# One-hot blocks as the stationary operand of an embedding look-up, with norms per group

**Trace summary.** How to read it: one execution, slowest core, us unless ns; L and a number is a source line. 1 busy time by engine, 2 the same in 40 slices (tenths; PEclk the granted TensorE clock), 3 DMA queues, 4 the chain that set the end, 5 groups by cost and what they waited for, 6 DMA issues and landing times.

```text
span 231.0 us, 5040 instructions
## 1 busy us (share of the span) xinstructions
PE 206.6 (89%) x1786; PEld 106.4 (46%) x1786; DVE 164.4 (71%) x448; ACT 143.2 (62%) x262; POOL 81.8 (35%) x190
## 2 busy tenths in 40 slices
PE   7799989658897698999998979899799999999995
PEld 7545547535455264646464636342243242332324
DVE  5688799668875566696685494849849848965663
ACT  2578771264766268767677855677766876657660
POOL 5407055007441663637389818449200000000000
PEclk9999999599999979999999999999999999999999
DMA  1380000000000000000000000015457155345402
GB/s 18 93 133 3 1 3 3 0 0 3 0 3 0 4 0 3 0 3 1 3 0 3 6 0 3 0 42 206 130 168 211 40 162 147 103 136 147 134 0 45
DMA packets 14712, 11.29 MB, mean 49 GB/s; under 512 B 9294, under 2 KB 10586, under 8 KB 14682
## 3 DMA queue, kind: packets, MB, share of 16 engines
q1 hardware_dynamic: 14302, 10.94, 17.5%
q10 hardware_dynamic: 386, 0.04, 0.1%
HBM read 9.80 MB, written 1.18 MB: 48 GB/s over the span
## 4 chain that ended last, share of the span: by engine, by line
PE 59%; DVE 22%; ACT 7%; issue 7%; POOL 4%; ACTq 0%; DVEq 0%; POOLq 0%
PE bank L1484 8%; PE bank L1379 7%; PE bank L1343 6%; PE bank L1331 4%; PE bank L1275 4%; DVE gy L882 4%; PE bank L1317 3%; PE bank L1351 3%; PE bank L1294 3%; PE bank L1208 3%; PE bank L1493 2%; PE bank L1230 2%; PE bank L1217 2%; PE bank L1177 2%; PE bank L1266 2%
## 5 line engine op out<-in xcount | busy, mean ns | idle before, releaser
L1141 ACT ACTIVATE hid<-bank,b_f,down 128x512 f32<-128x512 f32 x64 | 46.6, 772 | 18.9 <-PE bank L1379 18.9
L1484 PE MATMUL bank<-hid,w 128*64 128x512 f32 x128 | 34.5, 617 | 0.2 <-ACT hid L1141 0.2
L882 DVE SCALAR_TENSOR_TENSOR gy<-bank,b_f,gateb 128x512 f32<-128x512 f32 x32 | 23.7, 747 | 15.3 <-PE bank L1484 15.3
L719 DVE TENSOR_TENSOR ql<-bank,qh 128x512 f16<-128x512 f32 x32 | 21.8, 688 | 15.9 <-ACT qh L1032 15.9
L681 DVE TENSOR_TENSOR om<-bank,causal 128x512 f32<-128x512 f32 x32 | 20.5, 683 | 6.1 <-PE bank L1294 6.0
L1038 ACT ACTIVATE aT<-bank,down 128x512 f32<-128x512 f32 x32 | 20.2, 684 | 7.0 <-PE bank L1331 7.0
L1379 PE MATMUL bank<-xT,w_hi 128*128 128x512 f16 x64 | 24.5, 383 | 0.0
L1379 PE MATMUL bank<-xT,w_lo 128*128 128x512 f16 x64 | 24.3, 379 | 0.0
L1032 ACT ACTIVATE qh<-bank 128x512 f16<-128x512 f32 x32 | 19.0, 597 | 8.5 <-PE bank L1275 8.5
L1294 PE MATMUL bank<-qh,sTm 64*64 64x256 f16 x128 | 13.5, 273 | 7.5 <-DVE ql L719 2.9
L1331 PE MATMUL bank<-om,s 64*64 64x256 f32 x256 | 17.5, 389 | 0.0
(11 more groups left out here) (232 smaller groups left out, 460.6 us busy)
## 6 DMA issues: line engine op xcount, KB each, us to landing
gateb<-gate_d SPq DMA_DIRECT2D x64, 128.0 KB, 3.0
out_dram<-res SPq DMA_DIRECT2D x8, 128.0 KB, 1.9
w_raw<-in_L_ffn_W_dram SPq DMA_DIRECT2D x2, 256.0 KB
q_raw<-in_L_attn_Q_dram SPq DMA_DIRECT2D x2, 128.0 KB, 3.8
w<-in_L_ffn_W_dram SPq DMA_DIRECT2D x1, 256.0 KB
e_raw<-in_L_attn_E_dram SPq DMA_DIRECT2D x1, 128.0 KB
gate_d<-gT SPq DMA_DIRECT2D x4, 32.0 KB, 1.8
hid<-in_itok_BS_dram SPq DMA_DIRECT2D x5, 16.0 KB
```

The source lines that it names most:

```text
L719: dve.tensor_tensor(ql[:, u, n, :], q_bank(g, n)[:, :], qh[:, u, n, :], ALU.subtract).then_inc(q_used, 1)
L882: dve.scalar_tensor_tensor(out=gy[:, u, k, :], in0=bank[3 + k][:, :], scalar=b2_f[:, k:k + 1], in1=gateb[:, u, k, :], op0=ALU.add, op1=ALU ...
L1141: act.activation(hid[:, e, :], bank[e % 2][:, :], ACT.Gelu, bias=b1_f[:, e:e + 1], scale=down[:, 1:2]).then_inc(hid_ready, 1)
L1484: mm = pe.matmul(bank[3 + k][o:o + D, :], w2[:, 2 * k + par, :], hid[:, 2 * k + par, :], start=True, stop=True)
```

**Old kernel.**

- time, median of 3: 233.85 us (233.77 to 234.34)
- the profiled execution's own time: 232.75 us
- its span in the profile: 231.0 us
- TensorE matmul busy: 206.6 us (89%)
- VectorE busy: 164.4 us (71%)
- ScalarE busy: 143.2 us (62%)
- GpSimd busy: 81.8 us (35%)

**Task.**

```python
combined = jnp.concatenate([E_et[event_type], E_fc[fault_class], E_sc[syscall_class],
                            E_of[opcode_family], E_tt[transition_type], E_rc[result_class]], axis=-1)  # 6 x 16
z = ternary_linear(combined, W, b)          # 96 -> 64, W rounded to -1, 0, 1 times its mean size
h = layer_norm(z, gamma, beta)
h = h + attention(_layernorm(h), Q, E)      # 8 heads, mask is lower triangular
h = h + experts(_layernorm(h))              # 2 of 8 experts per token
```

**Modification.** In `look_up` a one-hot block of 128 tokens is now stationary and the three table parts (192 columns) are streamed. z comes out with tokens on the partitions, as three parts that VectorE adds by a reduction out of PSUM (`z_sum`); `fold_z` and the copies zT and z are gone. Two of the four one-hot blocks are made by one instruction. Means and variances come from VectorE's aggregation of the statistics, for each group; the square roots of groups 0 to 2 (embedding) and 0 and 1 (h) stand in the look-up loop, the others in the attention loop. GpSimd no longer computes variances, but now all embedding norms, and converts all indices. The last look-up stands behind the first `turn`, and the folding of the biases behind the first `project` of attention. The maximum of Q goes over the partitions through TensorE in place of a GpSimd reduction. The index loads come first in their queue, in shorter pieces.

```diff
-            def look_up(g, u):
-                pe.wait_ge(hot_ready, (g + 1) * NC)
-                wait(pe, zT_read, g)
-                for c in range(NC):
-                    pe.matmul(bank[4 + u][:, :], tab[:, c, 0:2, :].rearrange("p k d -> p (k d)"), hot[:, u, c, :],
-                              start=(c == 0), stop=False)
-                for c in range(NC):
-                    o = c % 2 * D
-                    mm = pe.matmul(bank[4 + u][o:o + D, :], tab[:, c, 2, :], hot[:, u, c, :],
-                                   start=False, stop=(c >= NC - 2))
-                mm.then_inc(zt_done, 1)
-            def fold_z(g, u):
...
+            def look_up(g):
+                u = g % 2
+                if g > 1:
+                    pe.wait_ge(z_summed, 2 * (g - 1))
+                pe.wait_ge(hot_ready, (g + 1) * 3)
                 for t in range(TG):
...
+                    o = bank[4 + 2 * u + t // 2][:, t % 2 * 3 * D:(t % 2 + 1) * 3 * D]
+                    for c in range(NC):
+                        mm = pe.matmul(o, hot[:, u, c, t * P:(t + 1) * P], tab[:, c, :, :].rearrange("p k d -> p (k d)"),
+                                       start=(c == 0), stop=(c == NC - 1))
                 mm.then_inc(z_done, 1)
...
+            def z_sum(g):
+                dve.wait_ge(z_done, g + 1)
+                for b in range(2):
+                    src = bank[4 + 2 * (g % 2) + b][:, 0:6 * D].rearrange("p (t k d) -> p t d k", t=2, k=3)
+                    dve.tensor_reduce(z[:, g * TG + 2 * b:g * TG + 2 * b + 2, :], src, AX.X,
+                                      ALU.add).then_inc(z_summed, 1)
...
             def z_moments(g):
-                dve.wait_ge(z_read, g + 2)
+                dve.wait_ge(z_summed, 2 * g + 2)
                 for t in range(TG):
                     tt = bass.ds(g * TG + t, 1)
                     dve.bn_stats(row(stats[:, tt, :]), row(z[:, tt, :])).then_inc(z_stats, 1)
+                dve.wait_ge(z_stats, (g + 1) * TG)
+                for t in range(TG):
+                    tt = bass.ds(g * TG + t, 1)
+                    dve.bn_aggr(row(mv1[:, tt, :]), row(stats[:, tt, :])).then_inc(z_var, 1)
```

VectorE's order after (the two first groups of one-hot blocks and the maximum of Q stand before it):

```diff
+            one_hots(2)
+            z_sum(0)
+            z_moments(0)
...
+            one_hots(3)
+            z_deviation(0)
+            z_sum(1)
+            z_moments(1)
+            one_hots(4)
+            z_deviation(1)
...
+            z_sum(2)
+            z_moments(2)
+            one_hots(5)
+            z_sum(3)
+            z_deviation(2)
             scales(0, 1)
+            h_moments(0)
+            one_hots(6)
+            z_sum(4)
+            deviation(0)
+            h_moments(1)
+            one_hots(7)
+            z_sum(5)
+            deviation(1)
...
+            s_lower(0)
+            z_sum(6)
```

ScalarE's order after, and TensorE's between the look-up loop and attention:

```diff
+            copies(1)
+            copies(2)
+            z_root(0)
+            copies(3)
+            z_root(1)
+            copies(4)
+            z_root(2)
+            copies(5)
             act.wait_ge(scale_ready, 1)
...
+            deviation(0)
+            copies(6)
+            deviation(1)
+            copies(7)
```

```diff
-            stay_warm(4)
-            fold_beta()
             turn(0)
+            pe.wait_ge(copied, NG * 3)
+            moment(0, 0)
+            look_up(NG - 1)
             pe.wait_ge(q_ready, 1)
-            fold_z(NG - 1, 1)
             for n in range(HP):
+                if n == 2:
+                    pe.wait_ge(z_summed, 2 * (NG - 1))
                 project(0, 0, n)
             turn(1)
-            pe.wait_ge(z_read, NG + 1)
-            moment(0, 0)
             attend(0, 0, first=True)
```

More of the change, by code:

```diff
@@ L242, in q_bank @@
         def q_bank(g, n):
-            return bank[(3, 4, 7, 5)[n]] if isinstance(g, int) and g == 0 else bank[(4, 7)[n % 2]]
+            return bank[(3, 2, 4, 5)[n]] if isinstance(g, int) and g == 0 else bank[(4, 7)[n % 2]]
         def tiles(g):
@@ L259, in _ @@
         def _(sp):
+            for n, a in enumerate(idx):
+                sp.dma_start(idx_i[n:n + 1, :, 0:XR],
+                             a.rearrange("(o a b) s -> o a (b s)", o=1, a=16)).then_inc(s_idx, 16)
             sp.wait_ge(emb_zero, 1)
-            for n in range(3, 6):
+            for n in (4, 5):
                 load_table(sp, n)
-            for n, a in enumerate(idx):
-                sp.dma_start(idx_i[n:n + 1, :], a.rearrange("(a b) s -> a (b s)", a=1)).then_inc(s_idx, 16)
             sp.dma_start(q_raw[0:D, :, :], Q.rearrange("h i j -> i h j")).then_inc(s_q, 16)
@@ L341, in _, with convert @@
             pool.sem_inc(s_sel, 1)
+            pool.wait_ge(s_idx, 96)
+            pool.wait_ge(idx_zero, 1)
+            def convert(a, b):
+                pool.tensor_copy(idx_b[0:6, a * GC:b * GC].rearrange("p (a x) -> p a x", x=XR),
+                                 idx_i[:, 2 * a:2 * b, 0:XR]).then_inc(idx_ready, 1)
+            convert(0, 1)
+            convert(1, 2)
+            convert(2, 4)
+            link(pool.tensor_copy(ident16[:, :], ident[:, :]))
+            convert(4, 6)
+            convert(6, 8)
             link(pool.memset(fold[:, :], 0.0))
@@ L379, in embed_norm @@
             def embed_norm(g):
-                lc = Steps(pool, pool_h, (g - 1) * LN1, LN1)
-                wait(pool, h_ready, g - 1)
-                lc.done(pool.tensor_tensor(hn[:, :, :], z[:, g * TG:(g + 1) * TG, :], over(mean1, g), ALU.subtract))
+                lc = Steps(pool, pool_h, g * LN1, LN1)
+                pool.wait_ge(ln1_ready, g + 1)
+                wait(pool, h_ready, g)
+                lc.done(pool.tensor_tensor(hn[:, :, :], z[:, g * TG:(g + 1) * TG, :], over(mv1[:, :, 0], g), ALU.subtract))
                 lc.settle()
@@ L535, in _, with one_hot @@
             link(dve.tensor_copy(row_id[:, :], row_i[:, :]))
-            dve.wait_ge(pe_tab, 1)
+            def one_hot(g, c):
+                u = g % 2
+                wait(dve, z_done, g - 1)
+                if c == 0:
+                    dve.wait_ge(spread, g * NC + 1)
+                    dve.tensor_scalar(hot[:, u, 0, :], bank[0][:, :], row_id[:, 0:1], None, ALU.is_equal).then_inc(hot_ready, 1)
+                elif c == 3:
+                    dve.wait_ge(copied, g * 3 + 1)
+                    dve.tensor_scalar(hot[:, u, 3, :], idx_c[:, u, 3, :], row_id[:, 0:1], None,
+                                      ALU.is_equal).then_inc(hot_ready, 1)
+                else:
+                    dve.wait_ge(copied, g * 3 + 3)
+                    dve.tensor_scalar(hot[:, u, 1:3, :], idx_c[:, u, 1:3, :], row_id[:, 1:2], None,
+                                      ALU.is_equal).then_inc(hot_ready, 1)
@@ new lines, in one_hots @@
+            def one_hots(g):
+                for c in (0, 3, 1):
+                    one_hot(g, c)
+            def z_sum(g):
[4 more added lines that the diff above has]
+                                      ALU.add).then_inc(z_summed, 1)
+            dve.wait_ge(tab_hi, 1)
@@ L543, in _ @@
             dve.tensor_tensor(tab[:, :, 2, :], tab_f[:, :, :], tab[:, :, 1, :], ALU.subtract).then_inc(tab_ready, 1)
-            def one_hot(g, u):
-                for c in range(NC):
[L548 to L554, removed]
+            one_hot(0, 3)
@@ L647, in _, with deviation, s_lower @@
-            one_hot(NG - 1, 1)
+                dve.wait_ge(h_stats, (g + 1) * TG)
+                for t in range(TG):
+                    tt = bass.ds(g * TG + t, 1)
+                    dve.bn_aggr(row(mv2[:, tt, :]), row(hstats[:, tt, :])).then_inc(h_var, 1)
+            def deviation(g):
+                dve.wait_ge(sd_ready, g + 1)
+                dve.reciprocal(rstd[:, tiles(g)], sd[:, tiles(g)]).then_inc(rstd_ready, 1)
+            def s_lower(g):
+                dve.wait_ge(s_hi_ready, g + 1)
+                dve.tensor_tensor(s16[:, :, 1, :], sn[:, :, :], s16[:, :, 0, :], ALU.subtract).then_inc(s_ready, 1)
@@ L818, in attend @@
                     m_lower(g + 1, 1 - u)
-                if first:
-                    z_moments(NG - 3)
-                    z_moments(NG - 2)
-                if g == 1:
-                    dve.wait_ge(z_stats, NT)
-                    moments(stats, mean1, NA, NT)
-                    add_eps(NA, NT)
+                if left >= 4:
+                    z_moments(g + 4)
                 if left == 1:
@@ L835, in attend @@
                     q_lower(g + 1, 1 - u, 3)
-                if g == 1:
-                    embed_scalars(NA, NT, 3, 2)
                 if left >= 3:
                     h_moments(g + 3)
-                if first:
-                    z_moments(NG - 1)
                 if left and not first:
                     sum_stats(g - 1)
+            dve.wait_ge(s_wgt, N_WGT)
+            dve.tensor_copy(beta_row[:, :], fb[0:D, 0:1].broadcast_to([D, P])).then_inc(beta_ready, 1)
+            m_lower(0, 0)
             for n in range(HP):
                 q_lower(0, 0, n)
-            m_lower(0, 0)
+            z_sum(7)
```

(143 more changed lines are left out.)

261 lines of the change are left out of this document (72 added, 189 removed).

**Estimate beforehand.** The prediction took the look-up loop to change from TensorE-bound to a VectorE and ScalarE ping-pong, with the gain later, in attention. Its terms summed as +2.3 - 3.8 = -1.5 us to 232.3 us, range 229.0 to 236.0.

**Outcome.** The edit cost 3.6% of the run time.

The changed kernel takes 242.0 us (median of 4, 241.84 to 243.92) against 234.09 us (233.77 to 234.49): ratio 1.0355, 95% interval 1.0308 to 1.0402. Forecast were 232.3 us, with a range to 236.0. The span of the profiled execution is 242.2 us, against 231.0. The profiled execution of the changed kernel is the longest on record (243.92 us; the others took 241.84 to 242.35), so the spans differ by 11.2 us where the medians differ by 7.9. On the chip of the first four experiments some executions were 3.7 to 6.0 us longer than the fastest of the same kernel (three of seven of the kernel before, two of four with the folding late, one of four with the roots behind the copies); the ratios leave these out, and the profile of the late folding is of one of them.

What follows compares the result with a forecast made beforehand.

Steps and rivals of the forecast that it cites:

- The look-up loop: Look-up loop: from TensorE-bound to a VectorE and ScalarE ping-pong; first transpose of attention 1 to 1.5 us later.
- 1 us more: Start of attention: last look-up, last sum and folding of the biases move there, costing 1 us more.
- The clock: Look-up loop: TensorE's clock falls while it waits; named only in the 236 us case, with no term of its own.
- The rival: Ping-pong costs 1 us a group, clock falls, attention starts 6 us later, regains 4: about 236 us; slower overall 0.32.
- The gain of 4 us in the attention groups: Second and third attention group: per-group norms and no GpSimd variance remove 4 of about 5 us of waits.
- 0.5 to 1 us: Attention groups: taken off the gain of 4 us because VectorE gets more aggregations there.
- The sum: Whole kernel: +2.3 - 3.8 = -1.5 us, giving 232.3 us.

Runs made afterwards that it cites:

- the first four experiments: Changed kernel with folding left out (1.0125), idle matmuls (1.0143) or roots behind copies (1.0176); kernel before with folding late (1.0172).
- all six experiments: The first four experiments and, on the changed kernel, moments of group g+4 behind `back` (1.0191) and three edits together (0.9800).

**Why the prediction was wrong.**

The kernel became 3.5% slower, where 0.7% faster was forecast. The main cause is that the folding of the biases now runs where everything waits for TensorE, and at half the clock. In the kernel before these 3.7 us of small TensorE products (37.5 to 41.3 us) stood in a gap in which TensorE awaited VectorE's norms anyway. The change puts them between the two halves of group 0's omega (TensorE's product of tokens and queries) in the first attention group, and there TensorE ran at 1.2 GHz. The distance between the halves grew from 2.2 to 8.9 us, 6.7 of the 11.2 us by which the profiled spans differ.

Three runs show it. With the folding left out (all but its four transposes), the changed kernel took 5.4 us less, and the halves stood 4.0 us apart. With idle matmuls in TensorE's waits and the folding in its new place, the clock was full as far as the end of the folding, the halves stood 5.2 us apart and the kernel took 5.0 us less. With the folding left out, the idle matmuls, and ScalarE's square roots behind its copies, they stood 2.5 us apart. By these differences the folding on the path costs an estimated 2.8 us at the full clock (5.2 less 2.5), and some 3.7 us of the distance (8.9 less 5.2) are the low clock. Moved there alone in the kernel before, the folding cost 1.7% (0.8 to 2.6%), about half of the loss, and made 8.9 us between the halves in the execution that was profiled.

Point by point:

- **The look-up loop: the mechanism right, the size right by luck.** It was said to change from TensorE-bound to a ping-pong in which ScalarE's roots wait for VectorE's moments and VectorE then for the copies, some 0.8 us a group, and the first transpose of attention to come 1 to 1.5 us later. VectorE waited 0.9 us in such a period, and with the roots put behind the copies the first transpose came 3.8 us earlier. It came 1.45 us later in the changed kernel (44.47 against 43.02), but not through the loop: the first look-up began 3.0 us later (15.40 against 12.37), and from there to the transpose the kernel took 29.07 us instead of 30.65, 1.6 us less. The forecast had nothing for the start, and a part of its 3.0 us is no effect of the change: with the same start as the kernel before, the kernel with the folding late began its first look-up at 14.82 us.
- **"1 us more" for the last look-up, the last sum and the folding at the start of attention: the term that failed.** From the first transpose to the omega of group 1 the kernel took 27.85 instead of 18.97 us: 8.9 us more. The folding's sixteen products alone had been read at 1.9 us in their old place. They took 3.6, and the whole folding 5.5 us (57.9 to 63.5 us); the last look-up took 2.7 us, against 1.5 with the idle matmuls.
- **The clock: named as the way it could go wrong, and not put into the sum.** The rival had TensorE's clock fall in the ping-pong's waits, attention start 6 us later and 4 be regained, 236 us. It placed the loss ahead of attention, and it fell behind the first transpose, where the work is done at half speed: from there to the omega of group 1 the granted clock was 0.65, after a loop in which TensorE was busy 19.7 of 25.4 us, with waits of 0.4 to 1.4 us before most look-ups and of 3.2 us before the first transpose. Idle matmuls in those waits left the time from the first look-up to the first transpose as it was, but the last look-up took 1.49 us, the sixteen products 1.94, and the kernel 5.0 us less. The Trainium skill, "TensorE: Matmul & The Clock Gate", Part 1, says that a throttled clock is the default state and that activity releases it. The traces agree: the granted clock of that stretch was 0.65 without and 0.92 with the idle matmuls.
- **The gain of 4 us in the attention groups: the mechanism was right, and it was taken back.** Norms computed per group did remove GpSimd's variances and the late batch, but the six attention groups took 75.5 us instead of 74.8. VectorE's moments of the group four ahead, 1.0 us, stand before VectorE's step `back`, which reads the attention's result out of a PSUM bank and adds it to h, and the next transpose needs that bank: TensorE waited 1.3 to 1.5 us there in three groups. The forecast had put "0.5 to 1 us" on VectorE's added work, counting it as load and not by its place in the order. With the moments put behind it the six groups took 70.8 us, 4.0 less than in the kernel before, and the kernel 238.8 instead of 242.0. About 2.2 of the 4.0 us are less idle time of TensorE and 1.8 shorter matmuls, at a granted clock of 1.00 instead of 0.98.
- **The sum.** It took 3.8 us for the gain, where its own terms (4 less 0.5 to 1) give 3.0 to 3.5. With these it would have been 232.6 to 233.2 us, still faster than before.

With the folding left out, the roots behind the copies and the idle matmuls together the kernel takes 229.05 us, 2% less than before. That is not a finished kernel: it hints at what the new look-up could bring if the folding stood in some gap for nothing, and no run shows this. No run had the moments mended as well.

Open: how much of the first three microseconds, by which the first look-up is late, is due to the index loads that now stand ahead of two table loads in their queue. The transposes of the tables began at 7.0 to 7.2 us in all profiles of the changed kernel and its variants, waiting for the last of these loads, and at 6.2 to 6.3 in the two of the kernel before and its variant. It was not tried by itself. Open too is why the clock is low in one execution and less so in another: the profiled execution of the changed kernel had a mean granted clock of 0.927, the four shorter ones 0.943 to 0.955.

**What to carry to other kernels.**

Work of no haste that stands in a gap of TensorE can be worth that gap twice: it costs nothing there, and it can keep the clock up for what follows. In the profiles the kernel before, with the folding in the gap, was at 1.2 GHz from 41 to 46.5 us and then at 2.4 as far as 81 (a granted clock of 0.98 to 1.00); with the folding late it was at 1.2 GHz from 45.5 to 50.6 us and again from 54.9 to 68. Before such a block is moved, look at what ends the wait at its old place and at its new one, and price it by rows at the lower clock if TensorE has been waiting. Added work on an engine with spare time is to be judged by what stands behind it in that engine's order (a bank that another engine needs), not by its busy share.

**What was not expected of the hardware.**

- The start differs from one execution to the next by more than a microsecond for the same instructions. Eight records of 128x128 products on `ones`, ahead of the first spread of the indices, took 1.11 us in the profiled kernel before and 2.02 us in the changed kernel and in all six experiments, and the eight of the table product 1.08 us against 1.29 to 1.97. The kernel before with the folding late has the same start as the kernel before, and its first look-up began at 14.82 instead of 12.37 us. The Trainium skill, in the same page and part, says that the number of matmuls done at the low clock at a kernel's start varies from run to run of one kernel. Whether that is what happened here is not shown: with the folding late the records took twice as long, but the trace gives a granted clock of 1.00 for them.
- Two bf16 comparisons joined into one of 1024 columns took 551 ns; a single one of 512 took 368 in the same kernel and 421 in the kernel before. A reduction of three parts out of PSUM over 384 columns, with a stride of 64 columns, took 547 ns; the forecast had 550. An aggregation of one tile's statistics took 158 ns, four in a row 0.38 us.
- ScalarE's root of 128x4 with its bias from a tile, and its input read in steps of two, took 303 ns; the one of the kernel before, without either, 206.
